# Node passes of a graph network: statistics of two rows at once, one bias product per pair, gather buffers released at the join

## The edit

- The statistics of two rows are taken by one bn_stats over 512 elements, which reads the two rows interleaved; its two groups (even and odd elements) are then one row each, and bn_aggr is dropped. ScalarE's square root divides the sum of squares by D.
- In n2 and n5 the bias product covers both rows of a pair (512 columns) instead of one (256 columns). The bias tile holds the bias twice.
- In n4 and n5 the gather for batch n + 4 waits for the join of batch n (pre_ready of the last pair) instead of batch_done. SyncE's loads still wait for batch_done.
- In n5 one VectorE operation of 1,536 columns combines all three pairs, after the product of the last one, and TensorE's next products wait for that one operation. The other kinds still combine pair by pair.
- The argument bounds_check=None is dropped from the indirect DMA calls, which leaves the default.

```diff
@@ -278,10 +277,11 @@
                 link(dve, dve.tensor_tensor(b_raw[:, :, :], b_raw[:, :, :], b_part[:, 1], ALU.subtract))
                 link(dve, dve.tensor_copy(b_part[:, 2], b_raw[:, :, :]))
                 for i, n in enumerate(names):
-                    o = bias3[n][:, :]
+                    o = bias3[n][:, 0:D]
                     link(dve, dve.tensor_scalar(o, b_part[:, 0, i, :], sel[0:3, 0:1], None, ALU.mult))
                     for k in (1, 2):
                         link(dve, dve.scalar_tensor_tensor(o, b_part[:, k, i, :], sel[0:3, k:k + 1], o, ALU.mult, ALU.add))
+                    link(dve, dve.tensor_copy(bias3[n][:, D:2 * D], o))
                 dve.wait_ge(load[1].sem, load[1].base)
                 link(dve, dve.tensor_copy(rel_hi[:, :, :], rel_raw[:, :, :]))
                 link(dve, dve.tensor_tensor(rel_raw[:, :, :], rel_raw[:, :, :], rel_hi[:, :, :], ALU.subtract))
...
@@ -1049,8 +1048,7 @@
             with ExitStack() as tmp:
                 inp = [[sb(f"in{j}{s}_{name}", [P, R, w], F32, tmp) for j, (_, w) in enumerate(ins)] for s in range(BSLOTS)]
                 u = [sb(f"u{s}_{name}", [P, R, wide], F32, tmp) for s in range(BSLOTS)]
-                stats = sb(f"stats_{name}", [P, 2, R, 6], F32, tmp)
-                mv = sb(f"mv_{name}", [P, BSLOTS, R, 2], F32, tmp)
+                stats = sb(f"stats_{name}", [P, BSLOTS, PAIRS * 6], F32, tmp)
                 dev = sb(f"dev_{name}", [P, BSLOTS, R], F32, tmp)
                 scale = sb(f"scale_{name}", [P, BSLOTS, R, 2], F32, tmp)
                 own = sb(f"own_{name}", [P, BSLOTS, R], F32, tmp)
...
@@ -1083,12 +1081,14 @@
                     for n in range(NBATCH + 1):
                         i, s = divmod(n, BSLOTS)
                         pp, r = (P, R) if n < NBATCH else (REST, 1)
-                        pool.wait_ge(batch_done[s].sem, batch_done[s].at(i))
+                        if not own_row:
+                            pool.wait_ge(batch_done[s].sem, batch_done[s].at(i))
+                        elif n >= BSLOTS:
+                            pool.wait_ge(pre_ready[PAIRS - 1].sem, pre_ready[PAIRS - 1].at(n - BSLOTS + 1))
                         for q in range(r):
                             pool.indirect_dma_start(
                                 out=inp[s][0][0:pp, q, :], out_offset=None, in_=ins[0][0][:, :],
-                                in_offset=bass.IndirectOffsetOnAxis(ap=o.ends[0:pp, n * R + q:n * R + q + 1], axis=0),
-                                bounds_check=None).then_inc(gathered[s].sem, 16)
+                                in_offset=bass.IndirectOffsetOnAxis(ap=o.ends[0:pp, n * R + q:n * R + q + 1], axis=0)).then_inc(gathered[s].sem, 16)
 
                 if matrix is not None:
                     @block.tensor
...
@@ -1108,15 +1108,17 @@
 
                         def multiply(i, s, n, pp, r):
                             for g, m in pairs(r):
-                                pe.wait_ge(row_ready[g].sem, row_ready[g].at(n))
+                                if kind != "gat" or g == 0:
+                                    pe.wait_ge(row_ready[g].sem, row_ready[g].at(n))
                                 pe.wait_ge(turned_sb[g].sem, turned_sb[g].at(n + 1))
+                                if bias is not None:
+                                    pe.matmul(out_ps[0:pp, g, 0:m * D], onesb[0:3, 0:pp], bias[:, 0:m * D], start=True, stop=True)
                                 for q in range(m):
-                                    if bias is not None:
-                                        pe.matmul(out_ps[0:pp, g, q * D:(q + 1) * D], onesb[0:3, 0:pp], bias[:, :], start=True, stop=False)
                                     for c in range(C2):
                                         z = (2 * q + c) * P
                                         last = pe.matmul(out_ps[0:pp, g, q * D:(q + 1) * D], xT[:, s % 2, g, z:z + pp], matrix[:, c, :],
-                                                         start=(bias is None and c == 0), stop=(c == C2 - 1))
+                                                         start=(bias is None and c == 0),
+                                                         stop=(c == C2 - 1), skip_group_check=bias is not None)
                                 last.then_inc(product[g].sem, 1)
                         batches(pe, (0, multiply), (1, turn))
 
...
@@ -1136,7 +1138,7 @@
 
                     def deviate(i, s, n, pp, r):
                         act.wait_ge(var_ready.sem, var_ready.at(n + 1))
-                        act.activation(dev[0:pp, s, 0:r], mv[0:pp, s, 0:r, 1], ACT.Sqrt, bias=eps[0:pp, :]).then_inc(deviation.sem, 1)
+                        act.activation(dev[0:pp, s, 0:r], stats[0:pp, s, 2:3 * r:3], ACT.Sqrt, bias=eps[0:pp, :], scale=1.0 / D).then_inc(deviation.sem, 1)
 
                     def normalise(i, s, n, pp, r):
                         act.wait_ge(acc_ready[s].sem, acc_ready[s].at(i + 1))
...
@@ -1199,23 +1201,31 @@
                         if kind == "conv":
                             dve.nop(nofuse=True)
                             dve.tensor_copy(us[0:pp, 0:r, D], dinv[0:pp, bass.ds(n * R, r)])
+                        us_all = us[0:pp, 0:r, 0:D]
+                        if kind == "gcn":
+                            for g, m in pairs(r):
+                                dve.wait_ge(product[g].sem, product[g].at(n + 1))
+                                for q in range(2 * g, 2 * g + m):
+                                    last = dve.scalar_tensor_tensor(us[0:pp, q, :], out_ps[0:pp, g, (q - 2 * g) * D:(q - 2 * g + 1) * D],
+                                                                    dinv[0:pp, bass.ds(n * R + q, 1)], b_g1[0:pp, :], ALU.mult, ALU.add)
+                                last.then_inc(row_ready[g].sem, 1)
+                            for g, m in pairs(r):
+                                dve.wait_ge(row_ready[g].sem, row_ready[g].at(n + 1))
+                            dve.sem_inc(acc_ready[s].sem, 1)
+                            dve.sem_inc(batch_done[s].sem, 1)
+                            return
+                        if kind == "gat":
+                            g = pairs(r)[-1][0]
+                            dve.wait_ge(product[g].sem, product[g].at(n + 1))
+                            o_ps = out_ps[0:pp, 0:g + 1, 0:min(r, 2) * D].rearrange("p g (r d) -> p (g r) d", d=D)
+                            dve.scalar_tensor_tensor(us_all, o_ps, 0.0, inp[s][2][0:pp, 0:r, 0:D], ALU.max, ALU.add).then_inc(row_ready[0].sem, 1)
+                            dve.wait_ge(row_ready[0].sem, row_ready[0].at(n + 1))
                         for g, m in pairs(r):
                             a, b = 2 * g, 2 * g + m
-                            o_ps = out_ps[0:pp, g, 0:m * D].rearrange("p (r d) -> p r d", d=D)
-                            if matrix is not None:
+                            if kind in ("sage", "rgcn1", "rgcn2"):
+                                o_ps = out_ps[0:pp, g, 0:m * D].rearrange("p (r d) -> p r d", d=D)
                                 dve.wait_ge(product[g].sem, product[g].at(n + 1))
-                            if kind in ("sage", "rgcn1", "rgcn2"):
                                 dve.tensor_tensor(us[0:pp, a:b, :], o_ps, ag[0:pp, a:b, 0:D], ALU.add).then_inc(row_ready[g].sem, 1)
-                            if kind == "gcn":
-                                for q in range(a, b):
-                                    last = dve.scalar_tensor_tensor(us[0:pp, q, :], o_ps[:, q - a, :], dinv[0:pp, bass.ds(n * R + q, 1)],
-                                                                    b_g1[0:pp, :], ALU.mult, ALU.add)
-                                last.then_inc(row_ready[g].sem, 1)
-                            if kind == "gat":
-                                dve.scalar_tensor_tensor(us[0:pp, a:b, :], o_ps, 0.0, inp[s][2][0:pp, a:b, 0:D], ALU.max, ALU.add).then_inc(row_ready[g].sem, 1)
-                            if kind == "conv":
-                                dve.tensor_tensor(us[0:pp, a:b, 0:D], inp[s][1][0:pp, a:b, 0:D], ag[0:pp, a:b, 0:D], ALU.add).then_inc(row_ready[g].sem, 1)
-                            if kind in ("sage", "rgcn1", "rgcn2"):
                                 dve.wait_ge(row_ready[g].sem, row_ready[g].at(n + 1))
                             if kind == "sage":
                                 dve.scalar_tensor_tensor(us[0:pp, a:b, :], us[0:pp, a:b, :], 0.0, inp[s][1][0:pp, a:b, 0:D], ALU.max, ALU.add).then_inc(sum_ready[g].sem, 1)
...
@@ -1224,20 +1234,21 @@
                                 dve.tensor_tensor(us[0:pp, a:b, :], us[0:pp, a:b, :], row, ALU.add).then_inc(sum_ready[g].sem, 1)
                             if kind == "rgcn2":
                                 dve.tensor_tensor(us[0:pp, a:b, :], us[0:pp, a:b, :], inp[s][2][0:pp, a:b, 0:D], ALU.add).then_inc(sum_ready[g].sem, 1)
-                        c = sum_ready if kind in ("sage", "rgcn1", "rgcn2") else row_ready
```

(44 more changed lines are left out.)

## The computation

```python
edge_index = jnp.stack([src, dst])
x = _layernorm(x + _L0_gnn_ref(x, ...))   # relu(mean_agg(x) @ W_l.T + b_l + x @ W_r.T) + x
x = _layernorm(x + _L1_gnn_ref(x, ...))   # two relational convolutions: x @ root + bias + sum over relations
x = _layernorm(x + _L2_gnn_ref(x, ...))   # segment_sum((x @ W + b)[col], row) / degree
x = _layernorm(x + _L3_gnn_ref(x, ...))   # relu(gcn_conv), then relu(gat_conv): attention over edges and self loops

def _layernorm(x, axis=-1, eps=1e-05):
    m = jnp.mean(x, axis=axis, keepdims=True)
    v = jnp.var(x, axis=axis, keepdims=True)
    return (x - m) / jnp.sqrt(v + eps)
```

## Baseline

| | before |
|---|---|
| median of 3 | 7332.71 us (7328.53 to 7334.5) |
| profiled execution | 7325.42 us, span 7323.7 us |
| TensorE busy | 4540.3 us (62%) |
| VectorE busy | 4620.6 us (63%) |
| ScalarE busy | 2568.8 us (35%) |
| GpSimd busy | 4881.0 us (67%) |
| HBM | 940.06 MB read, 470.69 MB written |

### Profiler output for the unedited kernel

How to read it: one execution, slowest core, us unless ns; L and a number is a source line. 1 busy time by engine, 2 the same in 40 slices (tenths; PEclk the granted TensorE clock), 3 DMA queues, 4 the chain that set the end, 5 groups by cost and what they waited for, 6 DMA issues and landing times. The chain is left out here.

```text
span 7323.7 us, 105763 instructions
## 1 busy us (share of the span) xinstructions
PE 4540.3 (62%) x20832; PEld 3153.5 (43%) x20832; DVE 4620.6 (63%) x14519; ACT 2568.8 (35%) x6398; POOL 4881.0 (67%) x4987
## 2 busy tenths in 40 slices
PE   5655455298888988999899893000188800004998
PEld 1211111176776767767566572000077700002665
DVE  7755455676888865578677665664355544445777
ACT  0133222254664223332255553444233300033445
POOL 0377677176777877778766576776666677676664
PEclk9655555599998999999999996555589955557999
DMA  1000000066995559965699776887678733377998
GB/s 18 6 2 2 6 2 2 14 195 209 307 312 186 144 186 307 309 195 144 217 352 355 284 204 227 304 310 214 191 270 269 257 106 102 90 209 241 338 331 297
DMA packets 568723, 1411.95 MB, mean 193 GB/s; under 512 B 166037, under 2 KB 324434, under 8 KB 568642
## 3 DMA queue, kind: packets, MB, share of 16 engines
q0 software_dynamic: 215840, 524.84, 25.6%
q1 hardware_dynamic: 296066, 578.31, 23.6%
q10 hardware_dynamic: 56736, 308.03, 10.4%
HBM read 940.06 MB, written 470.69 MB: 193 GB/s over the span
## 5 line engine op out<-in xcount | busy, mean ns | idle before, releaser
L1088 POOL DMA_INDIRECT in_n<-seg_d,ends_d x1955 | 1899.9, 972 | 902.5 <-issue 559.9
L1131 ACT COPY xT_n<-ps_n 128x512 f32<-128x512 f32 x975 | 509.1, 594 | 1636.9 <-PE ps_n L1106 1636.9
L1118 PE MATMUL ps_n<-w_g,xT_n 128*128 128x256 f32 x3128 | 845.9, 413 | 94.0 <-DVE u_n L1211 93.6
L1118 PE MATMUL ps_n<-w_root,xT_n 128*128 128x256 f32 x3128 | 814.6, 401 | 49.0 <-DVE u_n L1208 48.4
L1144 ACT ACTIVATE u_n<-u_n,scale_n 128x256 f32<-128x256 f32 x1564 | 796.3, 595 | 2.1 <-ACT u_n L1144 1.9
L1118 PEld LDWEIGHTS ps_n<-w_g,xT_n 128*128 128x128 f32 x3128 | 590.3, 200 | 222.8 <-issue 100.9
L1208 DVE TENSOR_TENSOR u_n<-ps_n,in_n 128x512 f32<-128x512 f32 x588 | 402.9, 685 | 405.9 <-DMA in_n<-seg_d,ends_d 266.9
L978 PE MATMUL ps_e<-acc_e,carry_d 128*128 128x260 f32 x10 | 4.6, 546 | 1053.3 <-DVE acc_e L898 790.6
L1118 PEld LDWEIGHTS ps_n<-w_root,xT_n 128*128 128x128 f32 x3128 | 569.0, 193 | 168.6 <-issue 53.6
L610 POOL DMA_INDIRECT sorted_lo<-outrec_lo,to_lo x400 | 383.2, 958 | 323.2 <-ACT to_lo L548 287.8
L1106 PE MATMUL ps_n<-ident,in_n 128*128 128x128 f32 x3910 | 487.1, 275 | 127.1 <-DVE in_n L1187 63.2
(11 more groups left out here) (349 smaller groups left out, 9534.6 us busy)
## 6 DMA issues: line engine op xcount, KB each, us to landing
in_n<-x SPq DMA_DIRECT2D x195, 768.0 KB
seg_d<-acc_e SPq DMA_DIRECT2D x800, 130.0 KB
in_n<-x SPq DMA_DIRECT2D x130, 780.0 KB
x<-u_n ACTq DMA_DIRECT2D x130, 768.0 KB
y<-u_n ACTq DMA_DIRECT2D x130, 768.0 KB
in_n<-y SPq DMA_DIRECT2D x130, 768.0 KB
x<-u_n ACTq DMA_DIRECT2D x65, 780.0 KB
in_n<-in_x_dram SPq DMA_DIRECT2D x65, 768.0 KB
```

The costliest lines, as they stand in the source:

```text
L1088: pool.indirect_dma_start(out=inp[s][0][0:pp, q, :], out_offset=None, in_=ins[0][0][:, :], in_offset=bass.IndirectOffsetOnAxis(ap=o.ends[0 ...
L1118: last = pe.matmul(out_ps[0:pp, g, q * D:(q + 1) * D], xT[:, s % 2, g, z:z + pp], matrix[:, c, :], start=(bias is None and c == 0), stop=( ...
L1131: last = act.copy(xT[:, s % 2, g, 0:m * D], turn_ps[:, g, 0:m * D])
```

## Measured

Run time went down by 2.3%.

| | before | after |
|---|---|---|
| median | 7330.62 us (4 runs, 7315.91 to 7334.5) | 7163.46 us (4 runs, 7157.06 to 7166.36) |
| span of the profiled execution | 7323.7 us | 7155.3 us |
| first pass | 516.3 us | 514.5 us |
| second pass | 510.1 us | 515.6 us |
| third pass | 601.9 us | 543.3 us |

The ratio is 0.9774 (95% interval 0.9757 to 0.9791): 167 us less, where 97 us were forecast. The length of a pass is the time from its first gather to the end of ScalarE's last operation on its output. Three passes hold 161 us of the 168 us by which the span fell: the third 58.6, the fifth 67.7, the sixth 34.6.

The account below looks back on a forecast made before the run. GpSimd's gathers were taken to bound passes one, two and four, gathered-row waits the fifth, TensorE and DMA the third, DMA rate the sixth. Gains of 65 + 12 + 20 = 97 us gave 7236 us, range 7185 to 7285.

Parts of the forecast that it names:

- The first, second and fourth pass keep GpSimd's pace: These node passes run at GpSimd's gather pace, 7.65 us per six gathers of a batch, so the change gains nothing there.
- The fifth pass gains 65 us from the earlier release: Fifth pass: gathers released at the join go back to back, 65 batches x (8.8 - 7.65) us = 75 us, counted as 65.
- The third pass gains 12 us: Third pass: fewer, wider bias matmuls free 33 us on TensorE, of which 12 us is counted.
- The saving on TensorE: Third pass: three fewer bias matmuls of 278 ns, the rest twice as wide, free about 0.5 us per batch, 33 us.
- The discount from 33 to 12 us: Third pass: VectorE's 79 us wait for stores looks like full DMA engines (0.99, 353 GB/s), so only 12 us counts.
- The sixth pass gains 20 us: Sixth pass: going from 337 to 353 GB/s gives 25 us; set against the single combine, 20 us is counted.
- the 353 that the sum took as a cap: Sixth pass: at 353 GB/s, the third pass's rate, a batch would take 9.0 us instead of 9.4.
- The statistics give only slack: Statistics: two of 409 ns become one of perhaps 650 and the aggregations go; slack only, no gain counted.
- One combine between the last product and the next: Sixth pass: one combine of all three pairs delays the next multiply, partly behind transposes; 25 us is counted as 20.
- The way to a slower kernel: First and third pass: interleaved statistics of 2 us each make VectorE need 10.3 us per batch; 7450 us, slower chance 0.04.

## Review

### Why the prediction was right in direction and too small in size

The kernel took 7163.46 us instead of 7330.62 us (ratio 0.9774, interval 0.9757 to 0.9791). The forecast was 7236 us with a range of 7185 to 7285 us, so the direction was right, the gain of 97 us was too small, and the time fell below the range.

**The main cause of the outcome** is the bias product per pair. TensorE set the pace of the third pass, and the change took it from 8.96 to 8.02 us per batch there. With the bias product alone put back to one per row, the kernel took 7262.64 us against 7314.16 us before on the same chip (ratio 0.9927): about 112 us of the gain was gone. The third pass went from 543.3 us back to 601.8 us (601.9 before the change), and the sixth from 608.9 to 660.2 us. The second cause is the early release of the gathers in the fifth pass: 590.7 to 523.0 us, and 588.9 us with the release alone put back. Put back one at a time, the parts do not add up to the whole: in the sixth pass the bias product gives 51 us and the statistics 32, together more than the 34.6 us that the pass gained, as one loop takes over where another is shortened.

**The first, second and fourth pass keep GpSimd's pace: right.** 314 gathers in 400 us in the first pass before and after, lengths within 6 us, which is inside the spread of these passes.

**The fifth pass gains 65 us from the earlier release: right.** It gained 67.7 us. Its gathers went from 341 in 500 us to 313 in 400 us, the pace of the other passes.

**The third pass gains 12 us: this step failed.** It gained 58.6 us, and two terms of it were wrong.

- The saving on TensorE was taken as 0.5 us per batch from the durations of the bias products; by those it is 6 x 278 - 3 x 385 = 513 ns. Matmuls overlap in this trace (a bias product of 0.28 us stood 0.21 us ahead of the next product), so a duration is not what one costs; the pitch, from start to start, is. From one bias product to the next it was 1.27 us per row before and 2.24 us per pair after, so 2 x 1.27 - 2.24 = 0.30 us per pair, 0.90 us per batch, 58.5 us over the pass. With two bias products of 256 columns issued in a row ahead of each pair, as many products and columns as before, the pass stayed at 544.1 us: what costs 0.30 us is each turn from f32 products to the bf16 bias product of three rows and back. Whether the format or the three rows make it so stays open.
- The discount from 33 to 12 us rested on the DMA engines being full at a share of 0.99, 353 GB/s, and on VectorE waiting 79 us for stores. Neither was a limit at that rate. After the change the pass ran at 394 GB/s with a share of 1.01, and VectorE waited 93 us for stores; without any bias product it ran at 404 GB/s. The share read about 1.0 at 353, 394 and 404 GB/s, so it cannot tell how much room is left. The Trainium skill has both halves of this: Perfetto Trace Analysis, "Identifying the Most-Contended Engine", advises judging DMA by bandwidth and not by occupancy, and its "Roofline" section puts the ceiling of a core that runs alone near 435 GB/s. This case agrees with the first by the numbers above. Of the second it shows 404 GB/s, and no run that stops at a ceiling.

**The sixth pass gains 20 us: right in sign, too small.** It gained 34.6 us. Its rate went from 337 to 359 GB/s, past the 353 that the sum took as a cap. The term was worked out from that cap and named neither of the two parts without which the gain is gone: with one bias product per row the pass took 660.2 us, and with the old statistics 640.5 us.

**The statistics give only slack: right for three of the four passes that take them, wrong for the sixth.** The two-row form took 689 ns where 650 were assumed, against two of 409 ns and two aggregations. With the old statistics alone put back the first and the third pass did not move (516.3 and 543.8 us), the fourth (516.0 us) stayed within its spread, and the sixth took 640.5 us, 32 us more. The chain of work in the sixth pass runs combine, batch_done, load, join. In the kernel before, batch_done does not come at the end of the combine where statistics are taken, but behind them: with the old form it went out behind the wait for its statistics, and the loads were issued 2.6 us after the combine's end, against 0.27 us now. That this wait, and not VectorE's longer work, makes the 32 us is read from the chain; no run moved the signal alone.

**One combine between the last product and the next: a real loop, mostly hidden.** With one bias product per row it set the pace of the sixth pass, 9.62 us a batch (TensorE's products, then 1.77 us of combine), and made that pass longer than before the change (660.2 against 643.5 us). With one per pair the plain loads hold the longest part of the chain (6700 to 6760 us):

```profile
by line: DMA in_n<-x 61.5%; DVE u_n L1221 11.7%; PE ps_n L1119 9.6%; DVE in_n L1189 9.6%; issue 3.9%; PE ps_n L1115 1.7%; SPq L1076 1.6%; DVE own_n L1182 1.1%; DVE own_n L1184 0.9%; DVEq L1179 0.2%; DVEq L1219 0.2%; DVE stats_n L1251 0.2%; 
```

Combining pair by pair again took the sixth pass from 608.9 to 599.3 us in one profile, less than the 12 us by which an untouched pass moved, and the intervals of the ratios (0.9761 and 0.9774) overlap; whether it costs anything there stays open.

**The way to a slower kernel,** interleaved statistics of 2 us each, did not come about: reading two rows 256 elements apart in turn cost 689 ns for 512 elements. Its 7450 us does not follow from its own terms either: 65 x (10.3 - 7.65) = 172 us in the first pass and 65 x (10.3 - 8.9) = 91 in the third, less the 65 of the fifth, give about 7531 us.

### What to carry to other kernels

Cost a small matmul between others by the pitch in the timeline, and count the turns between unlike products: a bf16 product of three rows set between f32 products of 128 rows cost 0.30 us per turn beyond its columns, so here it paid to make it wide and rare. Do not discount a gain because a DMA share reads 1.0 or because an engine waits for stores; compare with the highest rate that is known to be reached. When a buffer's release limits a stage, look at what stands ahead of the signal: moving gathers to the join gave 68 us, and by the chain of work a wait for statistics ahead of batch_done had cost 32 us though VectorE was 78% busy (311 of 400 us).

### What the hardware showed that was not expected

- Each turn of TensorE from f32 products to a bf16 product of three rows and back cost 0.30 us beyond the columns (pitch 2.54 against 2.24 us per pair at a granted clock of 1.00, the 2.4 GHz level), and two bf16 products in a row cost no more than one of the same total width.
- A bn_stats over 512 f32 elements, interleaved from two rows, took 689 ns against 409 ns for 256 contiguous ones: one per pair is cheaper than two, even before the aggregation (155 ns mean) is dropped.
- One core moved 404 GB/s between HBM and its own memory over 400 us.
